# Hyperbolic edge pass: sixteen edge tiles per coefficient step, weighted one-hots, and a new order of sums and dot products

**Trace summary.** How to read it: one execution, slowest core, us unless ns; L and a number is a source line. 1 busy time by engine, 2 the same in 40 slices (tenths; PEclk the granted TensorE clock), 3 DMA queues, 4 the chain that set the end, 5 groups by cost and what they waited for, 6 DMA issues and landing times. The chain is left out here.

```text
span 8752.0 us, 93896 instructions
## 1 busy us (share of the span) xinstructions
PE 5480.4 (63%) x22602; PEld 3730.4 (43%) x22603; DVE 4291.6 (49%) x12524; ACT 2310.0 (26%) x4457; POOL 3584.0 (41%) x3280
## 2 busy tenths in 40 slices
PE   3884667666379566688946555349954554554472
PEld 2553555555246444455524444226632332332461
DVE  9002777777722566644547777751133343344003
ACT  1222434434212232221114444213311121121120
POOL 4777666666432276500014444000026626650431
PEclk9997777787679788897967777659976676675796
DMA  2443333333221555500012222000013323331342
GB/s 59 116 112 95 94 95 96 96 96 94 52 81 40 80 155 157 147 2 8 11 36 65 56 59 56 6 8 11 11 55 88 88 48 92 89 75 46 101 126 71
DMA packets 412746, 629.02 MB, mean 72 GB/s; under 512 B 160612, under 2 KB 281543, under 8 KB 412426
## 3 DMA queue, kind: packets, MB, share of 16 engines
q0 software_dynamic: 176192, 350.67, 15.7%
q1 hardware_dynamic: 236234, 275.07, 10.4%
HBM read 483.04 MB, written 141.49 MB: 71 GB/s over the span
## 5 line engine op out<-in xcount | busy, mean ns | idle before, releaser
L747 POOL DMA_INDIRECT conv_rows<-rows_b,end_dst x832 | 828.5, 996 | 1539.8 <-SPq L2477 1148.5
L779 DVE TENSOR_TENSOR acc<-acc,ps 125x257 f32 (+1 forms) x1664 | 701.6, 422 | 857.0 <-issue 335.1
L2523 PE MATMUL ps<-conv_rows,conv_weight_of 128*125 128x256 f32 x1664 | 651.1, 529 | 660.9 <-issue 316.8
L747 POOL DMA_INDIRECT hyp_rows<-rows,end_dst x416 | 413.2, 993 | 1022.3 <-SPq L2038 491.4
L2523 PEld LDWEIGHTS ps<-conv_rows,conv_weight_of 128*125 128x125 f32 x1664 | 367.5, 250 | 944.6 <-issue 506.4
L311 POOL DMA_INDIRECT records_src<-by_src_edge_stage,by_src_edge_slot x400 | 551.1, 1378 | 499.6 <-DMA by_src_edge_stage<-edge_rows 381.5
L747 POOL DMA_INDIRECT gat_rows<-rows,end_dst x416 | 517.9, 1245 | 411.1 <-PE ps L1050 289.5
L980 ACT CAST xT<-ps 125x1024 bf16<-125x1024 f32 x416 | 418.2, 1013 | 834.6 <-issue 331.1
L747 POOL DMA_INDIRECT mpnn_rows<-rows_b,end_src x416 | 476.2, 1145 | 364.6 <-POOLq L1554 151.9
L475 POOL DMA_INDIRECT records_dst<-front_back,front_dst_addr x400 | 503.4, 1259 | 269.9 <-issue 269.9
L1362 PE MATMUL ps<-xT,experts_w 128*128 128x500 f32 (+1 forms) x1344 | 546.0, 543 | 54.2 <-DMA experts_w<-in_L_ffn_w 30.8
(11 more groups left out here) (573 smaller groups left out, 10691.2 us busy)
## 6 DMA issues: line engine op xcount, KB each, us to landing
mpnn_edge<-records_src SPq DMA_DIRECT2D x104, 512.0 KB
edge_rows<-front_edge_ring SPq DMA_DIRECT2D x100, 503.9 KB
by_src_edge_stage<-edge_rows SPq DMA_DIRECT2D x100, 503.9 KB
xT<-in_L_ffn_w SPq DMA_DIRECT2D x68, 512.0 KB
conv_rows<-rows_b,end_dst POOLq DMA_INDIRECT x832
front_attr<-in_edge_attr SPq DMA_DIRECT2D x100, 125.0 KB
rows_b<-acc SPq DMA_DIRECT2D x3, 3125.0 KB
second_w<-in_L_ffn_w SPq DMA_DIRECT2D x1, 8192.0 KB
```

The lines of the kernel that those rows point to most:

```text
L747: pool.indirect_dma_start(out=rows[:, n % U, t, :], out_offset=None, in_=table, in_offset=bass.IndirectOffsetOnAxis(ap=ends[:, n * G + t:n ...
L779: dve.tensor_tensor(here, here, S.ps[0:P, t % banks, 0:width], ALU.add).then_inc(added, 1)
L2523: pe.matmul(S.ps[0:P, t, 0:D], weight_of[:, q.slot, t, :], rows[:, q.slot, t, :], start=True, stop=True).then_inc(summed, 1)
```

**Timings so far.**

| | before |
|---|---|
| median of 3 runs | 8757.5 us (8750.15 to 8759.74) |
| profiled execution | 8753.7 us, its span 8752.0 us |
| busy, PE / PE weight load | 63% / 43% |
| busy, DVE / ACT / POOL | 49% / 26% / 41% |
| mean granted TensorE clock | 0.779 of full speed |
| gathers of the hyperbolic edges (L747 hyp_rows) | 416, from 4530.9 to 5473.9 us of the span |

**Reference program.**

```python
def mobius_add(x, y, c):
    x2, y2 = (_sqnorm(x), _sqnorm(y))
    xy = jnp.sum(x * y, axis=-1, keepdims=True)
    num = (1.0 + 2.0 * c * xy + c * y2) * x + (1.0 - c * x2) * y
    den = 1.0 + 2.0 * c * xy + c * c * x2 * y2
    return num / jnp.maximum(den, MIN_NORM)

def logmap(p, base, c):
    sub = mobius_add(-base, p, c)
    sn = _norm(sub)
    sc = jnp.sqrt(c)
    return 2.0 / (sc * _lam(base, c)) * _artanh(sc * sn) * sub / sn
```

**Modification.**

- One step now covers W = 16 tiles (26 steps, written out in the program) instead of a group of 8, so one chain of coefficients, of 38 instructions instead of 41, serves 16 tiles, on 16 elements per partition instead of 8.
- ScalarE no longer multiplies the gathered rows. It multiplies the bf16 one-hot by the coefficient into a float32 weighted one-hot (weigh), which replaces the plain widening and is TensorE's operand. The base node's share is carried in column D of the gathered rows, and the factor 1 - X is applied per node after the edges (a scale of 25 blocks).
- The copy of X out of PSUM moves from VectorE to ScalarE (own).
- Work fills the gap of each link instead of every second one; all 16 sums of the step before come ahead of all 16 dot products of the next, on VectorE, TensorE and ScalarE alike. The sums use two PSUM banks instead of four, the look-ups four instead of three.
- Gathered rows and table rows are 257 wide instead of 264. Two tables lie in the room of xT, which the layer norm ahead therefore no longer fills (turn=False).

```diff
-def coefficients(c, dve, b, X, Y, V, w, ask):
+def coefficients(c, dve, b, X, Y, V, w, own_share, ask):
...
-    c.step(stt(A, V, -2.0, Y, ALU.mult, ALU.add))
+    c.step(stt(A, V, 2.0, Y, ALU.mult, ALU.subtract))
...
-    c.step(ts(A, A, 1.0, None, ALU.add))
+    c.step(ts(own_share, A, -1.0, None, ALU.add))
...
-    c.step(stt(A, A, -1.0, cw, ALU.mult, ALU.mult))
-    c.link(tt(B, B, cw, ALU.mult))
-    return A, B
...
-    FILL_EVERY = 2
-    COEF = 41
+    W = 2 * G
+    NS = NT // W
+    RING = 3
+    COEF = 38
...
-            nodes = ctx.enter_context(nc.sbuf_tensor("hyp_nodes", [P, NB, D + 8], F32))
+            nodes = ctx.enter_context(nc.sbuf_tensor("hyp_nodes", [P, NB, D + 1], F32))
...
-                rows = mb("rows", [128, U, G, XG])
-                onehot_b, onehot = mb("onehot_b", [128, 2, G, P], BF16), mb("onehot", [128, U, G, P])
-                onehot_t = mb("onehot_t", [P, 2, G, 128])
-                X, V = mb("X", [128, 2, G]), mb("V", [128, 2, G])
-                Y, wts = mb("Y", [128, 2, G]), mb("wts", [128, 2, G])
-                cols = mb("cols", [128, 2, 13, G])
-                LB = 3
+                rows = mb("rows", [128, RING, W, D + 1])
+                onehot_b = mb("onehot_b", [128, RING, W, P], BF16)
+                room = S.xT[:].rearrange("p k n -> p (k n)")
+                weight_of = room[:, 0:W * P].rearrange("p (t e) -> p t e", e=P)
+                onehot_t = room[0:P, W * P:W * (P + 128)].rearrange("p (t e) -> p t e", e=128)
+                X, V = mb("X", [128, 2, W]), mb("V", [128, 2, W])
+                Y, wts = mb("Y", [128, 2, W]), mb("wts", [128, 2, W])
+                cols = mb("cols", [128, 2, 13, W])
+                LB = 4
...
+                def bank_of(t):
+                    return S.ps[:, 4 + t % LB, 0:D + 1]
...
-                    gather_groups(pool, ends, S.rows, rows, summed, gathered, go)
+                    for n in range(GROUPS):
+                        u, k = n % (2 * RING), n // 2
+                        if n >= 2 * RING:
+                            pool.wait_ge(summed, (n - 2 * RING + 1) * G)
+                        for t in range(G):
+                            pool.indirect_dma_start(
+                                out=rows[:, k % RING, (n % 2) * G + t, :], out_offset=None, in_=S.rows_c,
+                                in_offset=bass.IndirectOffsetOnAxis(ap=ends[:, n * G + t:n * G + t + 1], axis=0))\
+                                .then_inc(gathered[u], 16)
...
+                    def select(k):
+                        if k >= RING:
+                            dve.wait_ge(turned, 2 * (k - RING + 1))
+                            dve.wait_ge(weighed, (k - RING + 1) * W)
+                        dve.tensor_tensor(onehot_b[:, k % RING], bc_mid(S.iota[:, 0:P], W),
+                                          bc(local[:, k * W:(k + 1) * W], P), ALU.is_equal).then_inc(selected, 1)
...
+                    def dot(k, t):
+                        n = k * W + t
+                        if t % G == 0:
+                            dve.wait_ge(gathered[(2 * k + t // G) % (2 * RING)], 16 * G * (k // RING + 1))
+                        dve.wait_ge(own_in, n + 1)
+                        if n >= 2:
+                            dve.wait_ge(dotted, n - 1)
+                        dve.tensor_tensor_reduce(junk[:, t % 2, :], bank_of(t)[:, 0:D], rows[:, k % RING, t, 0:D],
+                                                 1.0, 0.0, ALU.mult, ALU.add, V[:, k % 2, t:t + 1]).then_inc(dotted, 1)
+                    def add(k, t, b):
+                        n = k * W + t
+                        dve.wait_ge(summed, n + 1)
+                        if n >= 1:
+                            dve.wait_ge(added, n)
+                        here = S.acc[:, bass.ds(b, 1), 0:D + 1].rearrange("p a c -> p (a c)")
+                        dve.tensor_tensor(here, here, S.ps[0:P, t % 2, 0:D + 1], ALU.add).then_inc(added, 1)
+                    def coefs(k):
+                        h = k % 2
+                        sums = [lambda t=t, b=b: add(k - 1, t, b) for t, b in enumerate(blocks_of(dve, k - 1))] \
+                            if k >= 1 else [None] * W
+                        dots = [lambda t=t: dot(k + 1, t) for t in range(W)] if k + 1 < NS else []
+                        gaps = iter(sums + dots)
...
-                        def fill_some():
-                            if c.n % FILL_EVERY == 0:
-                                fill()
-                        c = Chain(dve, coef_step, q.n * COEF)
-                        c.meanwhile = fill_some
+                        c = Chain(dve, coef_step, k * COEF)
+                        c.meanwhile = fill
...
-                        c.link(dve.tensor_copy(rows[:, q.slot, :, D], al))
...
+                        coefficients(c, dve, lambda j: cols[:, h, j, :], X[:, h], Y[:, h], V[:, h], wts[:, h],
+                                     rows[:, k % RING, :, D], ask)
...
+                    select(0)
+                    for t in range(W):
+                        dot(0, t)
+                    columns(0)
+                    for k in range(NS):
+                        if k + 1 < NS:
+                            select(k + 1)
+                        coefs(k)
+                    for t, b in enumerate(blocks_of(dve, NS - 1)):
+                        add(NS - 1, t, b)
...
-                        act.wait_ge(ready, q.n + 1)
-                        for t in range(G):
-                            v = rows[:, q.slot, t, 0:D]
-                            act.activation(v, v, ACT.Copy, scale=cols[:, h, 3, t:t + 1]).then_inc(scaled, 1)
...
+                    def own(k, t):
+                        n = k * W + t
+                        act.wait_ge(looked_up, n + 1)
+                        act.copy(X[:, k % 2, t:t + 1], bank_of(t)[:, D:D + 1]).then_inc(own_in, 1)
+                    def weigh(k, t):
+                        if t == 0:
+                            act.wait_ge(ready, k + 1)
+                        if k >= 1:
+                            act.wait_ge(summed, (k - 1) * W + t + 1)
+                        act.activation(weight_of[:, t, :], onehot_b[:, k % RING, t, :], ACT.Copy,
+                                       scale=cols[:, k % 2, 11, t:t + 1]).then_inc(weighed, 1)
...
+                    for k in range(NS):
+                        if k + 1 < NS:
+                            for half in range(2):
+                                open_half(k + 1, half)
+                        for t in range(W):
+                            if k >= 1:
+                                weigh(k - 1, t)
+                            if t in (12, 14):
+                                answer(k, (t - 12) // 2)
+                        for t in range(W):
+                            if k + 1 < NS:
+                                own(k + 1, t)
+                            if t == 3:
+                                answer(k, 2)
+                    for t in range(W):
+                        weigh(NS - 1, t)
...
+                    def look_up(k, t, b):
+                        n = k * W + t
+                        if t % G == 0:
+                            pe.wait_ge(opened, 2 * k + t // G + 1)
+                        if n >= LB:
+                            pe.wait_ge(dotted, n - LB + 1)
+                        pe.matmul(bank_of(t), onehot_t[:, t, :],
+                                  nodes[:, bass.ds(b, 1), :].rearrange("p a c -> p (a c)"),
+                                  start=True, stop=True).then_inc(looked_up, 1)
+                    def total(k, t):
+                        n = k * W + t
+                        pe.wait_ge(weighed, n + 1)
+                        if n >= 2:
+                            pe.wait_ge(added, n - 1)
+                        pe.matmul(S.ps[0:P, t % 2, 0:D + 1], weight_of[:, t, :], rows[:, k % RING, t, :],
+                                  start=True, stop=True).then_inc(summed, 1)
+                    for k in range(-1, NS + 1):
+                        new = k + 1 < NS
+                        if new:
+                            for half in range(2):
+                                turn_half(k + 1, half)
+                            blocks = blocks_of(pe, k + 1)
+                            for t in range(LB):
+                                look_up(k + 1, t, blocks[t])
+                        if k >= 1:
+                            for t in range(W):
+                                total(k - 1, t)
+                        if new:
+                            for t in range(LB, W):
+                                look_up(k + 1, t, blocks[t])
...
+                dots(x2, S.xn, S.xn)
+                ch.link(ts(g, x2, -1.0, 1.0, ALU.mult, ALU.add))
+                scale(acc, g)
                 for t in range(NB):
                     ch.step(stt(acc[:, t, :], S.xn[:, t, :], S.acc[:, t, D:D + 1], acc[:, t, :], ALU.mult, ALU.add))
                 ch.sync()
```

(125 more changed lines are left out.)

**After the run.** The kernel now needs 0.83% more time.

| | before | after |
|---|---|---|
| median, 10 runs each | 8757.61 us | 8832.35 us |
| after / before | | 1.0083, 95% interval 1.0068 to 1.0097 |
| profiled execution | 8753.7 us | 8841.03 us |
| edge stage, first gather to last sum | 993.1 us | 1092.2 us |
| VectorE busy in the stage | 696.5 us | 496.9 us |

The kernel became 0.8% slower: 75 us where 228 us less were forecast. A step is the distance between the copies of Y, the mean of 25 after, and twice the mean of 51 for the groups of eight tiles before. The two profiled executions differ by 87 us and their edge stages by 99 us; the rest of the program took 12 us less.

The account below looks back on a forecast made before the run. A group's round trip, not an engine, bounds the edge stage. 26 steps of 28 us, 728, plus 30 make 758, 235 less; scale 9 more, missing xT turning 1 or 2 less: 228 less, about 8530 us, range 8450 to 8640 us.

Parts of the forecast that it names:

- The round trip of a group bounds the stage, and taking it once per sixteen tiles saves time: Edge stage: no engine fills it; one trip per 16 tiles brings it to 758 us, 235 less than before.
- The start of a step, one-hots to first sum, 7.3 us: Step from its selection on: one-hots 2.3 us; turning, opening, first look-ups and first sum 5 us.
- Sixteen sums 10 us, two waits for ScalarE 1 us, four dot products and the third wait 2.5 us: Middle of a step: sums at 0.6 to 0.7 us each, 10; ScalarE waits 1; first dot products with a wait 2.5.
- Twelve further dot products in 7 us: End of a step: the dot products after the first four, paced by look-up, copy and dot, 7 us.
- another floor below the cycle: GpSimd in the edge stage: 0.95 + 0.31 = 1.26 us a tile, 20 us a step, below the cycle's 28 us.
- The strongest way to slower: Edge sums with two PSUM banks: 1.6 us a tile at low clock, cycle 42 us, kernel near 8860 us; slower 0.04.
- The scale of 25 blocks 9 us: Extra per-node scaling after the edges: 25 x 0.349 = 9 us added to the kernel.

**Why the prediction was wrong.**

The main cause: the change makes GpSimd issue the row gathers of a step in one unbroken run of sixteen instead of eight, and in the later part of such a run the semaphore increments by which the engines signal arrive some 3 us late. In the trace of the changed kernel the increments of VectorE's coefficient chain came 0.01 us after the instruction's end up to the sixth gather of a run, 1.56 us after the eighth and 3.3 to 3.7 us from the twelfth on. VectorE's waits that no instruction explains rose from 40.0 to 207.0 us in the edge stage, and the stage grew from 993.1 to 1092.2 us although VectorE had 200 us less to do. With nothing changed but pauses of 1.8 us on GpSimd after every fourth gather, these waits were gone, the stage took 842.2 us and the kernel 0.9818 of the kernel before (0.9783 to 0.9853). With the run of sixteen kept whole but held back until the next step's one-hots were made, so that it lay under the sums, they moved to the sums and added up to 206.3 us.

Step by step, as the prediction had them:

- *The round trip of a group bounds the stage, and taking it once per sixteen tiles saves time.* Right, once the gathers are out of the way: with only the first 48 gathers made, a step took 26.6 us and the stage 745.1 us, where 28 us and 758 us had been added up.
- *The start of a step, one-hots to first sum, 7.3 us.* Right: 7.7 us in the step read, from the selection at 4902.68 to the first addition at 4910.42.
- *Sixteen sums 10 us, two waits for ScalarE 1 us, four dot products and the third wait 2.5 us.* Right: 10.9 us for the sums with both waits, 1.8 us for the dot products.
- *Twelve further dot products in 7 us.* This is the term that failed: 20.4 us in the same step, 4923.25 to 4943.64. The first six of them, which begin under the gathers seven to sixteen or up to 3.3 us behind the last, took 15.8 us; the other six followed in 4.6 us. With the pauses all twelve took 6.5 us, so their own work had been sized rightly. The excess of 13.9 us is about the whole difference between this kernel's step of 40.4 us and the 26.6 us with only the first 48 gathers.
- *GpSimd is "another floor below the cycle", 20 us a step.* This is the reasoning that failed: the gathers were counted as GpSimd's throughput and nothing else. They were indeed done in 20 us, and GpSimd then sat idle for 21 us; the cost fell on the other engines. The changed kernel's stage is 347 us longer than that with only 48 gathers; with GpSimd made to wait for later points of progress, so that a step's gathers went out in two or four lots, it is 91 to 100 us longer, so some 250 us are the price of the unbroken run, its lower clock included, and what the rest is made of stays open. The trace of the kernel before held the sign: a 0.17 us instruction of VectorE that had waited 3.02 us for "remote", beside the last of a run of eight gathers.
- *The strongest way to slower: two PSUM banks make sum and addition take turns at 1.6 us a tile, 8860 us.* The time is near the measured 8832 us, but the mechanism did not happen: sums went at 0.69 us a tile. The nearness of the times is chance; with the gathers broken up the same two banks stand in a kernel 1.5 to 1.9% faster than before.
- *The scale of 25 blocks 9 us.* A little less: such scalings rose from 13.3 to 20.0 us of busy time, 6.7 us, as neighbours overlap. It did not decide anything.

TensorE's clock does not explain the loss: the granted clock in the stage was 0.71 before and 0.73 with the change. With the gathers in lots it was 0.84 and 0.85 for the same matmuls, so part of what the lots gave back came with a higher clock, and no run here parts the two.

What stays open is how a run of gathers holds up the increments. The gathers' own transfers don't pile up: in the step read, GpSimd finished issuing the last gather at 4935.3 us and its packets ended at 4936.8. Each gather brings sixteen packets of 4 bytes (256 small packets among the 768 of sixteen gathers), and the Trainium skill, page "DMA: Bandwidth & Descriptors", section "Why a DMA increments its semaphore by 16 and not by 1", says that each of the DMA engines taking part ends with an increment of the semaphore; the trace agrees with the count. Whether these increments or GpSimd's making of descriptors crowd out the engines' signals was not tried. Nor is there one fixed number of gathers for every kernel: in the kernel before with runs of sixteen, VectorE's unexplained waits began at the eleventh; and with the lots of four, after a break of only 2.25 us behind four gathers, signals were late again by the fifth or sixth gather that followed, which looks like a backlog that drains in breaks. Runs of sixteen in the kernel before made it 1.7% slower, but there the rows also came late, so that run alone would not have settled the matter.

**What to carry to other kernels.**

A gather engine that has time to spare is not free: look at how long it issues without a break, and at what the other engines wait for meanwhile. A chain of short instructions with gaps of 2 to 4 us that no instruction explains, beginning several gathers into a run, is the sign; spreading the gathers over the step, by waits on points of progress or even by a fill of scratch memory on the issuing engine, turned a loss of 0.8% into a gain of 1.8% here. When a step is made longer, check which ring is released in larger pieces by it.

**What the runs showed of the hardware.**

- Semaphore increments arrived late in the later part of an unbroken run of indirect gathers at 1.25 us each. In the changed kernel those of VectorE's own chain came 0.01 us after the instruction's end up to the sixth gather, 0.83 us after the seventh, 2.90 after the ninth and 3.3 to 3.7 from the twelfth to the sixteenth; waits on them ended up to 3 us after the last gather's issue did. With a fill of 1.8 us ahead of each four gathers no such wait was left.
- A fill of a scratch tile on GpSimd, 1.82 us, held some of VectorE's instructions and not others. Two TENSOR_SCALAR instructions on a 128x16 tile in SBUF (L1965 and L1944) that fell into the fills took 1.95 and 1.41 us instead of 0.19 and 0.17, and a dot product or an addition right behind one was held with it, to 1.88 and 1.00 us instead of 0.42. Where none of these fell into a fill, dot products and additions with one operand in PSUM, and a product of two 128x16 tiles, took their usual 0.42 and 0.17 us under it. The Trainium skill, page "SBUF — State Buffer", section "SBUF: two separate sides", calls the port pair that VectorE and GpSimd share an exclusive lock, held for a whole instruction, and names as the VectorE side of it two-port modes and operations with two SBUF inputs against a GpSimd operation that reads. The trace agrees: the fill reads nothing, and what it held was the operation with one input and its output in SBUF.
